# The experts' second product on plain fp32 tiles in place of split ones

**Profile.** How to read it: one execution, slowest core, us unless ns; L and a number is a source line. 1 busy time by engine, 2 the same in 40 slices (tenths; PEclk the granted TensorE clock), 3 DMA queues, 4 the chain that set the end, 5 groups by cost and what they waited for, 6 DMA issues and landing times.

```text
span 218.5 us, 2683 instructions
## 1 busy us (share of the span) xinstructions
PE 162.1 (74%) x752; PEld 122.0 (56%) x753; DVE 177.2 (81%) x353; ACT 97.9 (45%) x234; POOL 82.2 (38%) x83
## 2 busy tenths in 40 slices
PE   0889964999899798997989989899888592083012
PEld 0687853888676465665657657576545482040012
DVE  1957669587999999999999999997859996159724
ACT  2278334346383344624446244442279650054400
POOL 2500439130374282644826448269400631000010
PEclk9969965599999999999999999999999889558555
DMA  6970002300032401405014030110000000000003
GB/s 181 387 313 6 3 0 60 132 0 3 0 103 95 158 35 44 154 0 182 11 38 154 0 96 1 46 50 0 0 1 0 3 0 0 0 0 0 0 0 96
DMA packets 5354, 12.85 MB, mean 59 GB/s; under 512 B 600, under 2 KB 2776, under 8 KB 5088
## 3 DMA queue, kind: packets, MB, share of 16 engines
q1 hardware_dynamic: 4944, 12.53, 16.5%
q10 hardware_dynamic: 400, 0.20, 0.3%
HBM read 12.17 MB, written 0.56 MB: 58 GB/s over the span
## 4 chain that ended last, share of the span: by engine, by line
issue 26%; DVE 21%; POOL 19%; PE 18%; ACT 9%; POOLq 4%; DMA 2%; SPq 0%; DVEq 0%; ACTq 0%
PE ps L696 15%; POOL hlo L433 8%; DVE xn L1010 4%; POOL w1lo L386 4%; PE ps L693 4%; DVE hhi L1152 3%; POOL w2lo L391 3%; POOLq L67 3%; ACT PR L639 3%; POOL wqf L426 2%; DMA xs<-in_x 2%; DVE hmx L1307 2%; DVE l1w L1316 2%; ACT h L583 2%; DVE stats L999 1%
## 5 line engine op out<-in xcount | busy, mean ns | idle before, releaser
L583 ACT ACTIVATE h<-ps,b1cur 128x512 f32<-128x512 f32 x64 | 42.8, 688 | 51.6 <-DVE b1cur L1139 18.9
L433 POOL TENSOR_TENSOR hlo<-h,hhi 128x512 fp32r<-128x512 f32 x24 | 32.7, 1361 | 57.6 <-DVE hhi L1152 57.6
L1155 DVE TENSOR_TENSOR hlo<-h,hhi 128x512 fp32r<-128x512 f32 x40 | 46.1, 1152 | 1.4
L1152 DVE CAST hhi<-h 128x512 fp32r<-128x512 f32 x64 | 33.0, 533 | 2.4 <-ACT h L583 2.4
L696 PE MATMUL ps<-hhi,w2hi 128*128 128x512 f32 x64 | 27.6, 431 | 8.4 <-POOL hlo L433 7.5
L696 PE MATMUL ps<-xhi,w1hi 128*128 128x512 f32 x64 | 26.3, 411 | 2.0 <-POOL w1lo L386 2.0
L696 PE MATMUL ps<-xlo,w1hi 128*128 128x512 f32 x64 | 25.5, 398 | 0.0
L696 PE MATMUL ps<-xhi,w1lo 128*128 128x512 f32 x64 | 25.4, 397 | 0.0
L696 PE MATMUL ps<-hhi,w2lo 128*128 128x512 f32 x64 | 25.3, 395 | 0.0
L696 PE MATMUL ps<-hlo,w2hi 128*128 128x512 f32 x64 | 25.2, 394 | 0.0
L696 PEld LDWEIGHTS ps<-hhi,w2hi 128*128 128x128 f32 x64 | 12.0, 187 | 19.6 <-POOL hlo L433 13.4
(11 more groups left out here) (172 smaller groups left out, 302.8 us busy)
## 6 DMA issues: line engine op xcount, KB each, us to landing
raw<-in_experts SPq DMA_DIRECT2D x8, 512.0 KB, 4.8
G<-gates_dram SPq DMA_DIRECT2D x8, 512.0 KB, 4.0
l1w<-in_l1w SPq DMA_DIRECT2D x2, 1024.0 KB, 9.2
wf_raw<-in_ffnw SPq DMA_DIRECT2D x1, 560.0 KB, 11.6
xs<-in_x SPq DMA_DIRECT2D x2, 192.0 KB, 3.8
early_sb<-in_early SPq DMA_DIRECT2D x1, 333.0 KB, 3.7
out<-xs SPq DMA_DIRECT2D x2, 128.0 KB, 1.8
late_sb<-in_late SPq DMA_DIRECT2D x1, 223.0 KB, 4.0
```

The source lines that it names most:

```text
L433: eng.tensor_tensor(hlo[:, hs, :], h32[:, hs, :], hhi[:, hs, :].bitcast(F32), ALU.subtract).then_inc(s["lo_pool"], 1)
L583: eng.activation(h32[:, hs, :], ps[:, hs, :], ACT.Relu, bias=b1cur[:, slot, ft:ft + 1]).then_inc(s["h32_ready"], 1)
L1152: eng.tensor_copy(hhi[:, hs, :], h32[:, hs, :]).then_inc(s["hi_ready"], 1)
L1155: eng.tensor_tensor(hlo[:, hs, :], h32[:, hs, :], hhi[:, hs, :].bitcast(F32), ALU.subtract).then_inc(s["lo_dve"], 1)
```

**Timings so far.**

| | us |
|---|---|
| median of 3 runs | 219.61 (219.59 to 219.62) |
| span of the profiled execution | 218.5 |
| PE busy | 162.1 (74%) |
| DVE busy | 177.2 (81%) |
| ACT busy | 97.9 (45%) |
| POOL busy | 82.2 (38%) |

**Computes.**

```python
probs = jax.nn.softmax(x @ Wr + br, axis=-1)
...
gate = probs * keep
h = jax.nn.relu(jnp.einsum('bth,ehf->betf', x, W1) + b1[None, :, None, :])
y = jnp.einsum('betf,efh->beth', h, W2) + b2[None, :, None, :]
return jnp.einsum('bte,beth->bth', gate, y)
```

**Modification.** The second product takes h32 and W2 as they are, as fp32: one matmul per unit in place of three. hhi, hlo, w2hi and w2lo are gone, with the instructions that made them on ScalarE, VectorE and GpSimd. W2 stays in SBUF as loaded, in three slots `raw2`; W1 is loaded by itself to `raw1`, two slots, and is still split. ScalarE's ReLU waits for the second product that read the h32 tile, and down waits for h32. The loops are written out for all experts, so b1 and b2 are read where they were loaded and `b1cur` is gone. On VectorE the router, the scales of the last stage's weights (`ffn_scales`) and then all `take_y` stand one behind the other; the sums of experts 6 and 7 into acc, of which GpSimd had one, are VectorE's. On GpSimd, `wqf` follows the last split of W1. SP loads W2 of expert e + 1 and W1 of expert e + 2 ahead of the gates of e.

```diff
+W2SLOTS = 3
-        raw = sb("raw", [P, 2, F + FT * D])
+        raw1 = sb("raw1", [P, 2, F])
+        raw2 = sb("raw2", [P, W2SLOTS, FT * D])
-        w2hi = sb("w2hi", [P, 2, FT * D], F32R)
-        w2lo = sb("w2lo", [P, 2, FT * D], F32R)
-        b1cur = sb("b1cur", [P, 2, FT])
-        hhi = sb("hhi", [P, 4, 512], F32R)
-        hlo = sb("hlo", [P, 4, 512], F32R)
...
+            def load_first(e):
+
+                if e >= 2:
+                    eng.wait_ge(s["w1_split"], e - 1)
+                eng.dma_start(raw1[:, e % 2, :], experts[e, :, 0:F]).then_inc(s[f"raw1_loaded{e % 2}"], 16)
+
+            def load_second(e):
+
+                if e >= W2SLOTS:
+                    eng.wait_ge(s["down_done"], 2 * FT * (e - W2SLOTS + 1))
+                eng.dma_start(raw2[:, e % W2SLOTS, :], experts[e, :, F:]).then_inc(s[f"raw2_loaded{e % W2SLOTS}"], 16)
...
+            for e in range(2, E):
+                load_second(e + 1) if e + 1 < E else None
+                load_first(e + 2) if e + 2 < E else None
+                load_gates(e)
...
-            def split_low(e, slot):
+            def split_low(e):
-                eng.wait_ge(s["whi_ready"], 2 * e + 2)
-                if not fixed(e) or e >= 2:
-                    eng.wait_ge(s["down_done"], 2 * FT * (e - 1))
-                eng.tensor_tensor(w2lo[:, slot, :], raw[:, slot, F:], w2hi[:, slot, :].bitcast(F32),
-                                  ALU.subtract).then_inc(s["w2_split"], 1)
...
+            for e in range(2, E):
+                split_low(e)
+
+            eng.wait_ge(s["wmx_ready"], 1)
+            for c in range(7):
...
             for e in range(E):
                 for ft in range(FT):
                     for ci in range(2):
                         hs = h_slot(ft, ci)
                         eng.wait_ge(s["up_done"], 2 * (FT * e + ft) + ci + 1)
                         e0, f0, there = earlier(e, ft, 2)
                         if there:
-                            eng.wait_ge(*lo_count(e0, f0, ci))
+                            eng.wait_ge(s["down_done"], down_count(e0, f0, ci))
                         eng.activation(h32[:, hs, :], ps[:, hs, :], ACT.Relu,
-                                       bias=b1cur[:, slot, ft:ft + 1]).then_inc(s["h32_ready"], 1)
+                                       bias=b1T[:, FT * e + ft:FT * e + ft + 1]).then_inc(s["h32_ready"], 1)
...
+                    if ft == 2 and 1 <= e < E - 1:
+                        split_high(e + 1)
...
-                    eng.wait_ge(*lo_count(e, ft, ci))
-                    mm(dst, wh, hhi[:, hs, :], ft == 0, False)
-                    mm(dst, wh, hlo[:, hs, :], False, False)
-                    mm(dst, wl, hhi[:, hs, :], False, ft == FT - 1).then_inc(s["down_done"], 1)
+                    eng.wait_ge(s["h32_ready"], h32_count(e, ft, ci))
+                    mm(ps[:, y_bank(e % 2, ci), :], raw2[:, e % W2SLOTS, ft * D:(ft + 1) * D], h32[:, hs, :], ft == 0,
+                       ft == FT - 1).then_inc(s["down_done"], 1)
...
+            for part in range(1, 4):
+                router(part)
+            ffn_scales()
+            for e in range(E):
+                for ci in range(2):
+                    take_y(e, ci)
```

More of the change, by code:

```diff
@@ L212, in build, with h32_count, down_count @@
             shi_ready hqf_ready hqf_ready_p hqb_ready dn_ready o_ready out_ready out_stored
-            raw_loaded0 raw_loaded1 g_loaded0 g_loaded1 whi_ready w1_split w2_split up_done h32_ready hi_ready
-            b1_ready lo_dve lo_pool down_done y_mul y_done y_added""".split()
+            raw1_loaded0 raw1_loaded1 raw2_loaded0 raw2_loaded1 raw2_loaded2 g_loaded0 g_loaded1 whi_ready w1_split
+            up_done h32_ready down_done y_mul y_done""".split()
         s = {n: sem(n) for n in names}
         LAG = 2
[L220 to L227, removed]
+        def h32_count(e, ft, ci):
+            return 2 * (FT * e + ft) + ci + 1
+        def down_count(e, ft, ci):
+            return 2 * (FT * e + ft) + ci + 1
         def h_slot(ft, ci):
@@ L238, in earlier @@
             m = ft - back
-            return e + m // FT, m % FT, not (isinstance(e, int) and FT * e + m < 0)
-        def fixed(e):
-            return isinstance(e, int)
+            return e + m // FT, m % FT, FT * e + m >= 0
         def tok(c):
@@ L415, in _ @@
                               channel_multiplier=1).then_inc(s["mask_ready"], 1)
[L417 to L434, removed]
-            expert(0, 0)
-            expert(1, 1)
-            with eng.Fori(2, E - 3, 2) as e:
-                for slot in range(2):
-                    expert(e + slot, slot)
-            expert(E - 2, 0)
-            expert(E - 1, 1)
-            for ci in range(2):
-                t = slice(ci * 512, (ci + 1) * 512)
-                eng.wait_ge(s["y_mul"], 2 * (E - 2) + ci + 1)
-                eng.wait_ge(s["y_done"], 2 * (E - 3) + ci + 1)
-                eng.tensor_tensor(acc[:, t], acc[:, t], ytmp[:, ci, :], ALU.add).then_inc(s["y_added"], 1)
+            for e in range(2, E):
+                split_low(e)
+            eng.wait_ge(s["wmx_ready"], 1)
+            for c in range(7):
+                w = D if c < 6 else I
+                last = eng.tensor_scalar(wqf[:, c * D:c * D + w], wf_raw[:, c * D:c * D + w], winv[:, c:c + 1],
+                                         MAGIC, ALU.mult, ALU.add)
+            last.then_inc(s["wqf_ready"], 1)
             inv_root(0, 7)
@@ L596, in expert @@
                                 s["gt_evac"], 1)
-                    if ft == 2 and (1 <= e < E - 1 if fixed(e) else True):
-                        split_high(e + 1, 1 - slot)
-            expert(0, 0)
-            expert(1, 1)
-            with eng.Fori(2, E - 3, 2) as e:
-                for slot in range(2):
-                    expert(e + slot, slot)
-            expert(E - 2, 0)
-            expert(E - 1, 1)
+                    if ft == 2 and 1 <= e < E - 1:
+                        split_high(e + 1)
             for u, unit in enumerate(VWORK):
@@ L861, in expert @@
                                 last.then_inc(s["gt_ready"], 1)
-            expert(0, 0)
-            expert(1, 1)
-            with eng.Fori(2, E - 1, 2) as e:
-                for slot in range(2):
-                    expert(e + slot, slot)
-            down(E - 1, FT - 2, 1)
+            down(E - 1, FT - 2)
             vwork(0, 2)
-            down(E - 1, FT - 1, 1)
+            down(E - 1, FT - 1)
             vwork(2, 4)
             for half in range(2):
-                eng.wait_ge(s["y_done"], 2 * (E - 2) + half + 1)
+                eng.wait_ge(s["y_done"], 2 * (E - 1) + half + 1)
                 for j in range(4):
```

172 lines of the change are left out of this document (54 added, 118 removed).

**Forecast.** In the expert stage TensorE was taken to wait 17.4 us for VectorE with GpSimd, mostly splitting h. Savings of 6.3 (stage), 1.7 (front) and 0.5 (end) make 8.5 us: 219.61 to 211.1 us, range 208.9 to 213.8.

**After the run.** Run time went down by 4.4%.

| | before | with the change |
|---|---|---|
| median of the runs, us | 219.61 (219.57 to 223.91, 5 runs) | 210.24 (209.06 to 215.74, 5 runs) |
| ratio to before | | 0.956, 95% interval 0.951 to 0.961 |
| the same two kernels in a second set, us | 220.50 (218.82 to 223.83, 17 runs) | 210.38 (209.55 to 211.97, 6 runs) |
| ratio there | | 0.956, 95% interval 0.952 to 0.960 |

The forecast was 211.1 us in a range of 208.9 to 213.8. The first profiled execution of the changed kernel took 215.74 us with the clock granted at half from 20 to 46 us, so the profile shown here is that of the second set: a run of 210.26 us, span 208.5.

What follows compares the result with a forecast made beforehand.

Steps and rivals of the forecast that it cites:

- the stage: The experts, first product of xhi to last of w2lo: 105.5 us forecast, 6.3 less than 111.84.
- The second product: Per tile, one fp32 matmul of 0.864 us replaces three fp32r taking 0.695; TensorE's work rises 10.8 us.
- the 17.4 us of waiting: Expert stage before the change: the part of 111.84 us in which TensorE waits for VectorE with GpSimd.
- W1's split: GpSimd's w1lo at expert boundaries, the tightest wait left: seen about 3.1 us, wanted 3.12; 0.3 us allowed over six experts.
- The rival of 1.73 us per split: w1lo keeps 1.73 us, so TensorE stands 0.45 us in each of six experts: 213.5 us, chance 0.11.
- Four passes at the price of four fp32r products: Rival: an fp32 product costs 0.927 us instead of 0.864, 4.0 us more: 215.1 us, chance 0.09.
- Open weight loads: Rival: plain fp32 weights not loaded under the running product, 128 loads of 0.19 us exposed: 235.4 us, chance 0.04.
- the reservation about the repeated x: Point for open weight loads: the scores reloaded the same tile of x, while W2 changes each time.
- The front: Ahead of the experts: without GpSimd's two w2lo splits, two long normalisations become short, saving 1.7 us (1.2 to 1.9).
- The end: After the last products: VectorE gates and sums each half in turn, saving 0.5 us of 1.1 (0 to 1.1).
- Edits at no cost: Expert loads as two of half the size, SP's wait for w1_split, written-out loops, no bias copies: nothing further counted.
- The difference of span and time: The runs' median lies 1.1 us above the profiled span; kept, taking span 210.0 to 211.1 us.

Runs made afterwards that it cites:

- at 384: Changed kernel with the second product, gate multiplication and sum done on 384 of each 512 tokens: 196.64 us, ratio 0.895.
- the doubled w1lo: Changed kernel with GpSimd making each later expert's w1lo twice, first into a tile nobody reads: 216.72 us, ratio 0.982.
- half gave 204.26 us: Changed kernel with GpSimd's first W1 splits after the normalisations, and the first token half's second products split for experts 2 to 7: 204.26 us, ratio 0.927.
- none 208.33: Changed kernel with GpSimd's W1 splits for experts 0 and 1 waiting until the six normalisations are done: 208.33 us, ratio 0.945.

**Why the prediction was right.**

Its terms against the second set's profile, us:

| step | predicted | measured |
|---|---|---|
| an fp32 product of 512 columns | 0.864 | 0.858 |
| the stage | 105.5 (6.3 less) | 104.69 (7.15 less) |
| first product behind the normalisations | 1.7 less | 1.78 less |
| the end, to the transposes of xn | 0.5 less than 6.0 behind the products | 5.38 behind them, 0.6 less |
| first product of the experts | near 40.0 | 40.18 |
| spare time of w1lo | 0.02 (seen at 3.1, wanted at 3.12) | 0.2 |
| span | 210.0 | 208.5 |

*The second product.* The price read from the 462 columns of the scores held at 512, and at 384. The stage needs 192 x 0.234 + 128 x 0.429 = 99.8 us, with the 4.7 of logits, gates and attention and 0.3 for the colder first products 104.8; it lasted 104.69. TensorE waits for nothing in it, so the 17.4 us of waiting went entirely, for 10.8 us of more work as computed. The wait was for VectorE and GpSimd, as said. What the prediction did not weigh is that the two also held each other up: the kernel with all units of six experts split on VectorE keeps most of the stage's gain.

*The stage is 0.8 us shorter than forecast.* The price is 0.4 of it (64 x 0.006), the allowance of 0.3 for w1lo was not needed, and the first three products ran over by 0.34 us in place of 0.7, since the clock was higher (0.93 in that window). Against it stand 0.4 us, for an fp32r product in a dense step is 0.234 and not 0.2317.

*W1's split.* GpSimd took 1264 to 1277 ns every time, as assumed. The line's least, median and greatest, the wait, and the first of the six later splits:

```profile
L385 POOL TENSOR_TENSOR w1lo<-raw,w1hi x8: 1264/1267/1277, 33.8 to 125.5; 128x512 fp32r<-128x512 f32 x8
```

```profile
PEld ps L652 <- POOL w1lo L385: 2.5, 6, 0.4
```

```profile
63.12 1.26 POOL L385 TENSOR_TENSOR w1lo<-raw,w1hi 128x512 fp32r<-128x512 f32 x1 [25.89 <-ACT w1hi L494]
```

The 2.5 us stand on the weight loads alone, whose queue runs ahead, and TensorE's matmuls have no gap. That the margin was thin, the doubled w1lo shows: it lost 1.07 of each 1.27 us. It was 0.2 us and not 0.02, because the prediction's own terms, w1hi at 1.6 and a split of 1.26, make 2.9 and not the 3.1 that it goes on with; the split of 63.12 ends at 64.38, 2.8 us behind the products that end at 59.85 + 1.72. The rival of 1.73 us per split (213.5 us) needed a busy VectorE, and that had gone with the change; with all units split, and VectorE busy 93%, w1lo took 1.62 us on the mean.

*The rivals on price.* Four passes at the price of four fp32r products would have made 0.927 us; 0.858 fell clearly on the other side. Open weight loads would have put 0.19 us between the halves. The 128 loads take 190 ns, those of fp32r 188 to 191 in the same execution, and the halves step by 0.429. W2 changes with each part of F, so the reservation about the repeated x is gone too. The Trainium skill ("TensorE: Matmul & The Clock Gate", Weight-path perf modes) has fast weight load on only where the type is not fp32, and does not say which side fp32r is on. No duration here shows a difference: both types load in the same time, behind the running product.

*The front.* One long normalisation for each GpSimd split was the right mechanism: taking away the last two shortened the six by another 2.07 us and brought the first product 1.77 nearer, about 0.5 of it by the clock; adding two (shorter) ones cost 1.32.

*The end.* VectorE's second sum ends at 147.23, 2.36 us behind the products, as computed (2.4). The 0.5 us taken of the possible 1.1 was 0.6 at the transposes of xn, and 0.9 at the scores.

*Edits at no cost.* The loops and the loads stayed at nothing: written out alone, the loops gave 0.999.

*The difference of span and time* was kept at 1.1 us and was 210.26 - 208.5 = 1.8 in the run profiled. In the runs on record with both numbers it is 1.7 to 1.8 for the kernel before too (220.5 against 218.8), so the 1.1 came of setting the span of one execution against the times of others. That this hid 0.7 us of the miss is luck: the median came within 0.9 us of the forecast, while the span fell 1.5 below it: 0.8 of that is the stage, 0.4 the way from the products to the scores, 0.4 lies behind the scores, where nothing was forecast, and 0.1 is the front, less 0.2 for the later start of the normalisations.

What stays open is how much of the spread of the changed kernel's runs, 2.4 us in the second set, is the clock of the front: the record gives each run a mean clock (0.869 at 211.97 us, 0.891 to 0.893 in the four shortest), but a clock by stage only for profiled executions.

**What to carry to other kernels.**

Splitting fp32 into fp32r parts moves work from TensorE to the engines that split: here 0.70 us in place of 0.86 per tile on TensorE, for a cast and a subtraction of 128x512 elsewhere. So count both sides per stage, from starts without waits, and split only as many tiles as the splitting engines carry with slack: of 48 tiles half gave 204.26 us, none 208.33, all 209.92. Look, too, at what GpSimd runs beside VectorE's operations. Ahead of the stage, holding two subtractions back behind six short normalisations shortened these by 2.07 us. In the stage of the kernel before, VectorE's subtractions took 1152 ns on the mean beside GpSimd's share of the same work, where their median was 693, so work handed to GpSimd may give VectorE nothing back.

**What was not expected of the hardware.**

- A normalisation of 128x128 on VectorE lasts 0.34 us by itself and up to 1.31 beside a GpSimd subtraction of 128x512, about as long as that lasts; where two of the four subtractions took only 1.04 us, the six had a median of 1.08. So six short operations took 1.62, 3.69 or 5.48 us, in step with the number of GpSimd's splits. The Trainium skill ("GPSIMD Engine Reference", Specifications) says that GpSimd shares its SBUF interfaces with VectorE and names contention with VectorE's instructions that have two SBUF inputs or run in a 2-port mode. The rows agree that the two contend, and show that it comes in whole operations; that the normalisation is of either kind, no row shows.
- A subtraction of a tile from itself into plain fp32 took GpSimd 1.04 us, that of two tiles 1.26 to 1.28, into fp32r or fp32 alike, while VectorE was not dense beside it.
- The fp32 product's price per column is 0.858 / 512 = 1.68 ns at 512 columns, and 2 x 0.322 / 384 = 1.68 at 384, so 3.7 times that of the dense fp32r product (0.234 / 512 = 0.457 ns), not 4 or 3 times.
